# Attention's front reordered: V moved by ScalarE, its bias added per unit, norm factors behind the cosines, two units loaded first, peaks over six banks

**Trace summary.** How to read it: one execution, slowest core, us unless ns; L and a number is a source line. 1 busy time by engine, 2 the same in 40 slices (tenths; PEclk the granted TensorE clock), 3 DMA queues, 4 the chain that set the end, 5 groups by cost and what they waited for, 6 DMA issues and landing times.

```text
span 828.4 us, 19089 instructions
## 1 busy us (share of the span) xinstructions
PE 650.9 (79%) x5342; PEld 454.3 (55%) x5342; DVE 539.2 (65%) x1522; ACT 412.5 (50%) x876; POOL 377.3 (46%) x442
## 2 busy tenths in 40 slices
PE   5947888877840999993749999999996823999990
PEld 2302323334630999992425665556655622999990
DVE  6789999977452566552897777777543552565544
ACT  3645777744210566651654666555662311566660
POOL 6206999968475355542681210000132673454451
PEclk9977999998975899997785999999998965999995
DMA  7979999960011222214364111111001011222215
GB/s 202 332 227 226 223 226 224 228 176 10 20 40 48 74 72 72 72 53 133 90 224 158 40 40 41 40 38 39 2 2 76 30 45 52 75 72 72 71 44 162
DMA packets 87529, 84.32 MB, mean 102 GB/s; under 512 B 12064, under 2 KB 76696, under 8 KB 87192
## 3 DMA queue, kind: packets, MB, share of 16 engines
q1 hardware_dynamic: 81816, 71.73, 33.7%
q0 software_dynamic: 5632, 11.58, 4.3%
HBM read 37.95 MB, written 45.33 MB: 101 GB/s over the span
## 4 chain that ended last, share of the span: by engine, by line
PE 35%; issue 9%; DVE 3%; POOL 3%; DMA 1%; ACT 0%; SPq 0%; DVEq 0%; POOLq 0%
PE bank L623 6%; PE bank L632 6%; PE bank L1898 5%; PE bank L1837 4%; PE bank L1840 3%; PE bank L1874 2%; PE bank L1867 2%; PE bank L1871 2%; PE bank L1909 1%; DVE X L239 1%; POOL t_ln_rs L221 1%; DVE t_peak L1684 1%; PE bank L616 1%; PE bank L1849 1%; POOL t_A L1428 1%
## 5 line engine op out<-in xcount | busy, mean ns | idle before, releaser
L1684 DVE TENSOR_REDUCE t_peak<-bank 128x1 f32<-128x512 f32 (+2 forms) x192 | 107.2, 597 | 36.4 <-PE bank L1840 35.5
L786 POOL TENSOR_TENSOR UN<-work 128x512 f32<-128x512 f32 x64 | 82.0, 1293 | 51.9 <-DVE work L1013 51.3
L428 ACT ACTIVATE m_dx_tiles<-bank,m_e_b1all 128x128 f32<-128x128 f32 x224 | 64.0, 369 | 52.5 <-PE bank L623 51.0
L428 ACT ACTIVATE t_v_tiles<-bank,t_e_b1all 128x128 f32<-128x128 f32 x224 | 64.1, 369 | 52.2 <-PE bank L623 49.9
L400 POOL DMA_INDIRECT results<-t_A,t_e_to_row x56 | 53.7, 959 | 64.2 <-issue 34.8
L400 POOL DMA_INDIRECT results<-m_XC,m_e_to_row x56 | 53.7, 959 | 64.1 <-issue 37.7
L1160 PE MATMUL bank<-UN,ident 128*128 128x512 f32 x128 | 70.6, 634 | 14.7 <-POOL UN L786 14.4
L1013 DVE TENSOR_TENSOR_SCAN work<-bank,work 128x512 f32<-128x512 f32 x64 | 76.6, 1216 | 8.3 <-POOL UN L786 7.2
L532 DVE COPY UN<-w1all 128x512 f32 x112 | 47.9, 428 | 44.7 <-PE bank L623 31.9
L1456 POOL COPY t_tabs<-t_v_tiles 128x128 f32 (+1 forms) x16 | 5.7, 358 | 142.6 <-PE bank L1898 142.4
L632 PE MATMUL bank<-w2all,t_v_tiles 128*128 x448 | 60.5, 279 | 0.6 <-issue 0.6
(11 more groups left out here) (326 smaller groups left out, 1520.0 us busy)
## 6 DMA issues: line engine op xcount, KB each, us to landing
xrows<-m_nothing SPq DMA_DIRECT2D x25, 1032.0 KB, 19.4
w1all<-in_e_w SPq DMA_DIRECT2D x6, 1024.0 KB, 12.2
work<-results SPq DMA_DIRECT2D x16, 256.0 KB, 4.4
m_dx_tiles<-xrows SPq DMA_DIRECT2D x56, 64.5 KB
t_v_tiles<-xrows SPq DMA_DIRECT2D x56, 64.5 KB
t_tabs<-stacks SPq DMA_DIRECT2D x32, 96.0 KB, 2.2
work<-stacks SPq DMA_DIRECT2D x32, 96.0 KB, 2.1
m_tabs<-in_e_b SPq DMA_DIRECT2D x1, 1536.0 KB, 6.2
```

Source lines behind the costliest of these rows:

```text
L428: ins = act.activation(e.hid[:, mp, f * P:f * P + P], core.tiles(2 + mp)[:, f, :], ACT.Gelu, bias=row(e.b1all, x)[:, f:f + 1])
L786: g.tensor_tensor(hc[:, k % 4, :], h[:, k % 2, :], c_sb[:, k % 2, :], ALU.mult).then_inc(hc_ready, 1)
L1684: v.tensor_reduce(peak[p][:, qt, a, ss[0]:ss[-1] + 1], bank[:, ACROSS[a], 0:len(ss) * w].rearrange("p (j n) -> p j n", n=w), AX_X, ALU.max ...
```

**Old kernel.**

| before | |
|---|---|
| median of 3 runs | 834.49 us (834.28 to 835.48) |
| the profiled execution | 830.34 us, span 828.4 us, mean granted clock 0.894 |
| busy over the span | PE 79%, DVE 65%, ACT 50%, POOL 46% |
| 407.50 to 434.80 us: busy | DVE 24.52, POOL 23.51, ACT 17.25, PE 15.26; PE clock 0.88 |
| 434.80 to 443.70 us: busy | PE 8.39, DVE 6.77, ACT 6.07, POOL 2.40; PE clock 0.50 |
| eviction of q or k on ScalarE (L1528), 128x512 | 0.69 us each |
| V with its bias on VectorE (L1636), 128x512 | 0.69 us each, 4 of them |
| first read of a peak on VectorE (L1684) | starts at 434.08 us |
| reads of unit 0's six rounds, two banks each | 1.28, 1.29, 1.16, 1.16, 1.29 and 0.84 us, from 434.08 to 442.84 us |
| unit 2's first peak on TensorE (L1837) | starts at 452.39 us |

**Task.**

```python
normed = _layer_norm(x, ln1_g, ln1_b)
qkv = (normed @ Wqkv + bqkv).reshape(B, S, 3, H, hd)
q, k, v = ...                                    # each [B, H, S, hd]
q = q * cos + _rotate_half(q) * sin
k = k * cos + _rotate_half(k) * sin
scores = jnp.einsum('bhqd,bhkd->bhqk', q, k) / math.sqrt(hd)
scores = jnp.where(causal[None, None], -jnp.inf, scores)
attn = jax.nn.softmax(scores, axis=-1)
attn_out = jnp.einsum('bhqk,bhkd->bhqd', attn, v)
attn_out = jnp.transpose(attn_out, (0, 2, 1, 3)).reshape(B, S, D) @ Wo + bo
x = x + attn_out
```

**Change tried.** ScalarE copies V from its bank into SBUF without the bias (`keep_v`), behind q and k of each batch; GpSimd adds the bias where it copies a unit's V for the outputs (`values`). GpSimd multiplies with the cosines of batches 2 and 3 one group of norm factors earlier, and two later groups follow them. SyncE loads units 0 and 1 as soon as batch 0's stacks are stored, before it stores batch 1. The peaks of units 0 and 1 go through banks 0 to 5 in pairs; VectorE reads the first three rounds of unit 0 between its last operations on batches 2 and 3. To free the banks, the second rotation and the turned tiles use others.

```diff
-    ROT = (7, 0)
+    ROT, UN_BANK = (7, 3), (0, 1, 2, 1)
...
+    ROUNDS = (0, 2, 4, 0, 2, 4, 0, 2, 4, 2, 4, 0)
+    read_before = lambda r: max([i + 1 for i in range(r) if ROUNDS[i] == ROUNDS[r]], default=0)
+    read_of = lambda f: max(i + 1 for i in range(len(ROUNDS)) if ROUNDS[i] == f)
+    pair_of = lambda u, n: (ROUNDS[len(PEAKS) * u + n], ROUNDS[len(PEAKS) * u + n] + 1)
...
             keep(0, 0)
-            keep(1, 1)
             for x in range(2):
                 sp.wait_ge(part_out[x][0], 16 * PLACED)
             load(0, 0)
+            load(1, 1)
+            keep(1, 1)
             keep(2, 0)
-            load(1, 1)
             keep(3, 1)
...
             times_cos(1)
             norm_pool(g, core, ln_0, 0)
+            times_cos(2)
             norm_pool(g, core, ln_0, 1)
-            times_cos(2)
+            times_cos(3)
             norm_pool(g, core, ln_0, 2)
             norm_pool(g, core, ln_0, 3)
-            times_cos(3)
...
-                g.tensor_copy(va[p][:, :, :, 0:HD],
-                              V[:, bass.ds(tile0, TT), bass.ds(col0, 32)].rearrange("p t (h d) -> p t h d", d=HD))\
-                    .then_inc(va_ready, 1)
+                bias = bv[:, bass.ds(col0, 32)].rearrange("p (h d) -> p h d", d=HD).unsqueeze(1).to_broadcast([P, TT, 4, HD])
+                g.tensor_tensor(va[p][:, :, :, 0:HD],
+                                V[:, bass.ds(tile0, TT), bass.ds(col0, 32)].rearrange("p t (h d) -> p t h d", d=HD),
+                                bias, ALU.add).then_inc(va_ready, 1)
...
+            def keep_v(b):
+                act.wait_ge(v_ready, LEAD + b + 1)
+                act.activation(V[:, b * TT:b * TT + TT, :], core.tiles(6), ACT.Identity).then_inc(v_kept, 1)
+
             norm_scalar(act, ln_1, X, UN, 0)
             act.wait_ge(qkv_in, 16 * 3)
             keep_uT(0)
             norm_scalar(act, ln_1, X, UN, 1)
             keep_qk(0)
+            keep_v(0)
             norm_scalar(act, ln_1, X, UN, 2)
             keep_uT(1)
             keep_qk(1)
+            keep_v(1)
             keep_parts(0, 0)
             keep_uT(2)
             norm_scalar(act, ln_1, X, UN, 3)
             keep_parts(0, 1)
             keep_qk(2)
+            keep_v(2)
             keep_parts(1, 0)
             keep_uT(3)
             keep_parts(1, 1)
             keep_qk(3)
+            keep_v(3)
...
             def times_sin(b):
-                v.wait_ge(v_ready, LEAD + b + 1)
-                v.tensor_tensor(V[:, b * TT:b * TT + TT, :], core.tiles(6),
-                                bv[:].unsqueeze(1).to_broadcast([P, TT, D]), ALU.add).then_inc(v_kept, 1)
...
-            for b in range(1, NB):
+            for b in range(1, NB - 1):
                 times_sin(b)
                 take_first(b - 1)
                 rotate(b)
                 take_second(b - 1)
+            times_sin(NB - 1)
+            take_first(NB - 2)
+            rotate(NB - 1)
+            read_peaks(0, 0, 0, pair_of(0, 0))
+            take_second(NB - 2)
+            read_peaks(0, 0, 1, pair_of(0, 1))
             take_first(NB - 1)
+            read_peaks(0, 0, 2, pair_of(0, 2))
             take_second(NB - 1)
...
+            def first_peaks(u, n):
+                seen = read_before(len(PEAKS) * u + n)
+                for a in range(2):
+                    if seen:
+                        pe.wait_ge(peak_read, LEAD + 2 * seen - 1 + a)
+                    cross(u, u, n, a, pair_of(u, n))
...
             def prepare():
                 pe.wait_ge(unit_in[0], 64)
-                for n in range(len(PEAKS)):
-                    peaks(0, 0, n)
+                first_peaks(0, 0)
+                pe.wait_ge(qk_ready, LEAD + 2 * NB)
+                pe.wait_ge(sin_ready, LEAD + 2 * NB)
+                pe.wait_ge(v_kept, LEAD + NB)
+                for n in range(1, len(PEAKS)):
+                    first_peaks(0, n)
                 pe.wait_ge(unit_in[1], 64)
-                peaks(1, 1, 0)
+                first_peaks(1, 0)
                 turn_shift(0, 0)
                 for n in range(1, len(PEAKS)):
-                    peaks(1, 1, n)
+                    first_peaks(1, n)
...
                 pe.wait_ge(low_ready, LEAD + u + 1)
+                if first:
+                    pe.wait_ge(peak_read, LEAD + 2 * read_of(FIRST))
                 scores(u, q, 0)
                 if more > 1:
                     pe.wait_ge(unit_in[q2], 64 * (i2 + 1))
                 coming_peaks(0)
+                if first:
+                    pe.wait_ge(peak_read, LEAD + 2 * read_of(LAST))
                 scores(u, q, 1)
```

More of the change, by code:

```diff
@@ L1519, in keep_uT @@
                 act.wait_ge(v_ready, LEAD + b - 1)
-                act.activation(uT[b % 2][:], bank[:, b, :], ACT.Identity, bias=vec[:, LN1B:LN1B + 1],
+                act.activation(uT[b % 2][:], bank[:, UN_BANK[b], :], ACT.Identity, bias=vec[:, LN1B:LN1B + 1],
                                scale=vec[:, LN1G:LN1G + 1]).then_inc(uT_ready, 1)
@@ L1661, in take_second, with read_peaks @@
                                     ALU.subtract).then_inc(part_ready[x], 1)
+            def read_peaks(u, p, n, across=ACROSS):
+                qt, ss = PEAKS[n]
+                w = (qt + 1) * P
+                for a in range(2):
+                    v.wait_ge(peak_scored, LEAD + NP * u + 2 * n + a + 1)
+                    v.tensor_reduce(peak[p][:, qt, a, ss[0]:ss[-1] + 1],
+                                    bank[:, across[a], 0:len(ss) * w].rearrange("p (j n) -> p j n", n=w),
+                                    AX_X, ALU.max).then_inc(peak_read, 1)
             for b in range(NB):
@@ L1697, in prepare @@
             def prepare():
-                for n in range(len(PEAKS)):
-                    read_peaks(0, 0, n)
+                for n in range(3, len(PEAKS)):
+                    read_peaks(0, 0, n, pair_of(0, n))
                 split_peaks(0, 0)
                 for n in range(len(PEAKS)):
-                    read_peaks(1, 1, n)
+                    read_peaks(1, 1, n, pair_of(1, n))
             def normalise(u):
@@ L1796, in turn_un @@
                 for t in range(TT):
-                    tr = pe.transpose(core.tiles(b)[:, t, :], UN[:, b * TT + t, :], core.ident[:])
+                    tr = pe.transpose(core.tiles(UN_BANK[b])[:, t, :], UN[:, b * TT + t, :], core.ident[:])
                 tr.then_inc(un_turned, 1)
@@ L1824, in _, with cross, peaks @@
             pe.wait_ge(uT_ready, LEAD + NB)
[L1825 to L1829, removed]
+            def cross(u, q, n, a, across):
                 qt, ss = PEAKS[n]
                 w = (qt + 1) * P
+                out = [bank[:, across[a], i * w:i * w + w] for i in range(len(ss))]
+                for i, s in enumerate(ss):
+                    pe.matmul(out[i], QS[q][group(a), s, qt * P:qt * P + P], KS[q][group(a), s, 0:w],
+                              start=True, stop=False, skip_group_check=True)
+                    for h in range(2):
+                        mm = pe.matmul(out[i][:, qt * P:], hide[group(a, 64), 0, h, :], hide[group(a, 64), 1, h, :],
+                                       start=False, stop=(h == 1), skip_group_check=True)
+                mm.then_inc(peak_scored, 1)
+            def peaks(u, q, n):
                 for a in range(2):
                     pe.wait_ge(peak_read, LEAD + NP * u + 2 * n - 1 + a)
[L1835 to L1842, removed]
+                    cross(u, q, n, a, ACROSS)
+            def first_peaks(u, n):
+                seen = read_before(len(PEAKS) * u + n)
+                for a in range(2):
+                    if seen:
+                        pe.wait_ge(peak_read, LEAD + 2 * seen - 1 + a)
+                    cross(u, u, n, a, pair_of(u, n))
             def turn_shift(u, p):
```

**Predicted.** Between residual join and first scores, GpSimd's rotation, VectorE's reads and finally unit 2's loads were taken as bounds. Of some 6 us gained on the peaks, 3.3 stay: 834.5 becomes 831.2 us, range 827.8 to 834.4.

**Outcome.** Run time stayed within half a per cent, down by 0.31%.

The kernel with the change takes 833.32 us (median of 20 runs, 829.03 to 836.49) against 835.57 us before (20 runs of the same session): ratio 0.9969, 95% interval 0.9955 to 0.9982. That is 0.31% faster, 2.6 us by the ratio; the forecast was a fall from 834.5 to 831.2 us, or 0.39%.

The account below looks back on a forecast made before the run.

Parts of the forecast that it names:

- Earlier cosines: GpSimd's rotation in the front: norm factors ahead of the cosines removed, up to 2.7 us for batch 2, 5.4 for batch 3.
- V on ScalarE: Four added evictions, 0.69 us each, before the next batch's norms and turns; 2 us of the cosines' gain given back.
- Six banks: Peaks of units 0 and 1 go at VectorE's busy time, 7.0 us a unit instead of 8.8.
- Batch 3's parts wait for the late stores of batch 1: Batch 1's stores go 4.2 us later; copies of batch 3's parts reuse that buffer and wait until about 432.
- unit 2's loads as the bound: Loads wait for batch 3's stores, hardly earlier; TensorE waits until about 448.9 instead of 452.39, keeping 3.3 of some 6 us.
- what is given back: Loop behind the front: paced by TensorE, paying nothing for GpSimd's added bias; no loss from TensorE's clock was counted.

**Why the prediction held in its sum and missed in two of its steps.**

All instants here are us behind the front's first norm on ScalarE (396.58 us in the trace before, 399.01 after), since both executions vary ahead of it, where no line was changed. Two marks serve throughout: unit 2's first peak product on TensorE, and unit 0's second product with V, which stands in the first unit of the loop.

The main cause of the 0.31% is the earlier load of units 0 and 1. With SyncE's order alone put back (batch 1's stores ahead of unit 0's load, batch 2's ahead of unit 1's), and all else changed, the time was back at that of the kernel before (ratio 1.0006, interval 0.9984 to 1.0029, against 0.9969, 0.9955 to 0.9982, for the whole change), and TensorE waited 10.1 us for the two loads instead of 2.4. In the traces early loads are not enough by themselves: in the kernel before they left VectorE's first read at 37.5 us and unit 2's first peak at 55.6, both unmoved, while the whole change brings them to 31.4 and 49.5. The time of that kernel (0.9981, 0.9956 to 1.0007) does not decide it. That it is the reads placed between VectorE's last operations which turn the early load into early peaks is argued from the order of VectorE's list; no kernel without those reads alone was run. The parts overlap: of the 6.1 us at unit 2's first peak, putting back the order of loads takes away 4.7, the two banks 5.1, and the late cosines 2.6.

**Earlier cosines.** The forecast had the cosines of batch 3 up to 5.4 us earlier and gave back 2 of them for V on ScalarE. They start 3.4 us earlier, 26.2 instead of 29.6 us, as forecast. In the time, this order by itself shows no share: with it undone, unit 2's first peak came 2.6 us later, yet the ratio was 0.9964 (0.9947 to 0.9980), the same as with it.

**V on ScalarE.** The forecast counted its four copies as a cost (0.69 us each; they took 0.60), and it is the part to drop. They stand in front of the next batch's norms, and early in the front TensorE waits for ScalarE there: batch 1's turned tile comes 0.9 us later with them, TensorE waits 0.7 us for it where it did not wait before, and batch 0's stores go out 0.7 us later. With V and its bias back on VectorE the ratio was 0.9927 (4 runs, 0.9906 to 0.9948). The marks of that trace account for 1.3 us of the 0.42% that lie between the two ratios (3.5 us of 835); where the rest goes is open. GpSimd's bias per unit is not it in the loop: the period is 10.03 us a unit with either.

**Six banks.** The forecast let the peaks of units 0 and 1 go at VectorE's busy time, 7.0 us a unit instead of 8.8. Unit 1's six rounds took 8.8 us before, take 6.6 now, and took 8.8 with all rounds back on two banks. In that trace unit 2's first peak came 5.1 us later, at 54.7. The time gave 0.9982 (0.9964 to 1.0000) for two banks, so only the direction is likely.

**Batch 3's parts wait for the late stores of batch 1.** This came as forecast: ScalarE waits 3.1 and 1.3 us for them.

**The first step that missed: unit 2's loads as the bound.** The forecast had the stores of batch 3 start hardly earlier, the loads of unit 2 come at 444.88 us, and TensorE stand until 448.9 (both from the start of the span before), a gain of 3.3 us at that mark (452.17 in the timeline; the 452.39 that the forecast names would make it 3.5). In fact the stores start 1.5 us earlier, take 0.6 us less to issue, and SyncE waits 0.9 us less for their landing, so that the loads go out 3.0 us earlier (45.3 instead of 48.3). The wait that remained, in the waits of the changed kernel from 425 to 462 us:

```profile
ACT work L1547 <- DMA stacks<-work: 4.4, 2, 3.1
...
PE bank L1849 <- DMA t_tabs<-stacks: 2.4, 1, 2.4
...
PEld bank L1849 <- DMA work<-stacks: 0.4, 1, 0.4
```

TensorE loses 0.4 us there (the last line), and the gain at the mark is 6.1 us. The bound is close all the same: with V on VectorE, where the mark comes 0.8 us earlier, TensorE waits 0.5 us for that load.

**The second step that missed: what is given back.** The sum had no term for TensorE's clock. Unit 2's first peak is 6.1 us earlier, the second product with V 3.7, since the loop's first unit now takes 10.3 us between them instead of 7.9. The granted clock was 0.5 (1.2 GHz) until 58.9 us, before and after, so work pulled forward was pulled into the slow stretch. Over all eight traces, one of each kernel, the length of that unit goes with its time at the low clock:

| kernel | unit 2's first peak | clock back at 1.0 | low clock in the unit | first peak to second product |
|---|---|---|---|---|
| before | 55.6 | 58.9 | 3.3 | 7.9 |
| before, with the early loads alone | 55.6 | 59.1 | 3.5 | 8.0 |
| changed, cosines late again | 52.2 | 56.1 | 3.9 | 8.2 |
| changed, V back on VectorE | 48.7 | 56.0 | 7.3 | 9.7 |
| changed, TensorE kept at work with added products | 50.9 | 59.4 | 8.5 | 10.3 |
| changed, order of loads and stores put back | 54.2 | 62.7 | 8.5 | 10.3 |
| changed | 49.5 | 58.9 | 9.3 | 10.3 |
| changed, two banks again | 54.7 | 64.5 | 9.8 | 10.5 |

All are us; the fourth column is the third less the second. The changed kernel and the one with the cosines late again run the same code between the two marks, and take 10.3 us with 9.3 us at the low clock against 8.2 with 3.9. The two misses, 2.8 us too little gained and 2.4 us given back unseen, nearly cancel: 3.7 us in the traces where 3.3 were forecast, and 2.6 us (1.5 to 3.8 by the interval) in the time. That the sum came so near is luck. The table is a relation among traces, and the attempt to remove the low stretch only moved it, so the price of the clock is read, not tested by taking it away.

**What to carry to other kernels.**

Before pulling a load forward, look for the first reader in program order: here the early loads alone left that reader where it was in the trace, and the earlier reads waited when the loads were late again. Test a bundle by undoing its parts one at a time: here undoing one part took the gain away, and undoing another, a move from a busy engine to a less busy one, more than doubled it. A part of that move's price (1.3 us in the traces) came because the less busy engine's list stood on the chain at that moment. When work moves to the other side of a change of clock, price it at the clock where it lands.

**What the runs showed of the hardware.**

Two traces show the low clock beside a busy TensorE. In the kernel before it stayed at 1.2 GHz from 430 to 454 us although TensorE is recorded busy 1.8 to 2.0 us of every 2 us from 436 us on. With 13 added products of 128x512 float32 in TensorE's gaps the clock stayed at 2.4 GHz until 49.2 us behind the front's first norm, where it fell at 31.6 us without them. It then fell 3.8 us after the last added product, in a window recorded busy for 2.00 of 2 us, while TensorE ran bf16 products on 48 and 64 rows.

The clock returned between 56.0 and 64.5 us behind the first norm in the eight traces. They are one of each kernel, so that kernel and execution are not told apart by them; but the kernel before and the changed one agree at 58.9, and the changed kernel with one part put back lies on both sides of it. The mean clock of a whole execution differs between executions of one kernel, too: 0.882 to 0.894 in the changed kernel's 20 runs. By the table, the loop's first unit took 7.9 to 10.5 us with it, so a mark behind that instant can be off by some 2 us in a single trace (an estimate from these eight).

The Trainium skill, page TensorE: Matmul & The Clock Gate, section Part 1: The HAM clock gate, says that the throttled clock is the default and that activity releases it, and that the moment of release varies from run to run. The 56.0 to 64.5 us here are in line with a varying moment, though they come from eight kernels. In the kernel before, the clock stayed low for 18 us with TensorE recorded busy for nearly all of them; there the measurement decides.
